# Third edge stage of a graph network: the z rows and their recurrence move into one PSUM bank, and two layers share another

**Profile.** How to read it: one execution, slowest core, us unless ns; L and a number is a source line. 1 busy time by engine, 2 the same in 40 slices (tenths; PEclk the granted TensorE clock), 3 DMA queues, 4 the chain that set the end, 5 groups by cost and what they waited for, 6 DMA issues and landing times. The chain is left out here.

```text
span 12159.1 us, 152891 instructions
## 1 busy us (share of the span) xinstructions
PE 6639.9 (55%) x28883; PEld 4231.1 (35%) x28910; DVE 8076.1 (66%) x17775; ACT 2018.3 (17%) x4394; POOL 9142.6 (75%) x9326
## 2 busy tenths in 40 slices
PE   2000011111110088888888888864767777777775
PEld 2000011111110043343333333333555656665663
DVE  8877467777763357777777777763666666666665
ACT  3111111111111051000000000001333333333332
POOL 7777777777777776777777777777777777777776
PEclk7555555555555588888888888875888888888886
DMA  6444444444444352222222222222222222222221
GB/s 168 122 118 117 114 128 117 117 118 117 117 118 117 94 171 85 74 68 76 68 76 72 68 76 68 72 68 45 72 69 75 72 69 70 70 75 70 71 69 49
DMA packets 746419, 1095.16 MB, mean 90 GB/s; under 512 B 267136, under 2 KB 366991, under 8 KB 744766
## 3 DMA queue, kind: packets, MB, share of 16 engines
q1 hardware_dynamic: 257925, 571.52, 12.9%
q0 software_dynamic: 307920, 288.23, 12.8%
q10 hardware_dynamic: 179944, 229.99, 6.6%
HBM read 535.89 MB, written 553.01 MB: 90 GB/s over the span
## 5 line engine op out<-in xcount | busy, mean ns | idle before, releaser
L143 POOL DMA_INDIRECT g<-in_edge_attr,idxs x3072 | 2955.3, 962 | 938.1 <-issue 857.5
L143 POOL DMA_INDIRECT yg<-ytab,idx x2693 | 2735.3, 1016 | 821.9 <-issue 814.1
L143 POOL DMA_INDIRECT msg<-Y,idx x2775 | 2655.5, 957 | 848.2 <-issue 845.5
L1619 PE MATMUL ps<-x_part,hot 128*128 128x448 bf16 x10500 | 2215.7, 374 | 0.0
L616 DVE SCALAR_TENSOR_TENSOR run<-run,sameD 128x80 f32<-128x80 f32 x3072 | 906.2, 295 | 1323.3 <-DMA g<-in_edge_attr,idxs 877.6
L1619 PEld LDWEIGHTS ps<-x_part,hot 128*128 128x128 bf16 x10500 | 1058.3, 103 | 1310.0 <-issue 488.3
L2086 PE MATMUL ps<-y_part,hot 128*128 128x448 f32 x5376 | 1453.2, 428 | 7.6 <-DVE hot L2275 7.6
L1754 DVE SCALAR_TENSOR_TENSOR run<-run,same,msg 128x64 f32<-128x64 f32 x3125 | 891.3, 285 | 727.8 <-DMA msg<-Y,idx 620.0
L1005 PE MATMUL ps<-hot 128*98 128x128 bf16 x3072 | 373.1, 315 | 1816.8 <-DVE hot L723 1816.8
L2086 PEld LDWEIGHTS ps<-y_part,hot 128*128 128x128 f32 x5376 | 1157.4, 219 | 275.2 <-issue 125.7
L1005 PEld LDWEIGHTS ps<-hot 128*98 128x98 bf16 x3072 | 332.7, 202 | 1857.3 <-DVE hot L723 1857.3
(11 more groups left out here) (418 smaller groups left out, 10795.1 us busy)
## 6 DMA issues: line engine op xcount, KB each, us to landing
R<-run SPq DMA_DIRECT2D x390, 320.0 KB, 2.3
msg<-Y ACTq DMA_DIRECT2D x6400, 0.2 KB
msg<-Y SPq DMA_DIRECT2D x6400, 0.2 KB
R<-run SPq DMA_DIRECT2D x195, 512.0 KB, 3.9
R<-run SPq DMA_DIRECT2D x124, 800.0 KB, 5.6
v<-in_edge_attr ACTq DMA_DIRECT2D x384, 256.0 KB
yg<-ytab SPq DMA_DIRECT2D x6144, 0.1 KB
RA<-runS SPq DMA_DIRECT2D x256, 256.0 KB, 3.0
```

The lines of the kernel that those rows point to most:

```text
L143: eng.indirect_dma_start(out=out, out_offset=None, in_=table, in_offset=bass.IndirectOffsetOnAxis(ap=index, axis=0)).then_inc(sem, 16)
L1619: last = nc.tensor.matmul(psX[:, u, :], hot[:, u, i, :], part[:, i * HB2 * D:(i + 1) * HB2 * D], start=i == 0 and part is parts_x[0], stop ...
```

**Old kernel.**

| what | value |
|---|---|
| median of three runs | 12151.72 us |
| the profiled execution | 12160.96 us, span 12159.1 us |
| GpSimd (POOL) busy over the span | 9142.6 us, 75% |
| VectorE (DVE) busy over the span | 8076.1 us, 66% |
| TensorE (PE) busy over the span | 6639.9 us, 55% |
| ScalarE (ACT) busy over the span | 2018.3 us, 17% |
| first row-by-row fetch of the stage issued at | 8430.02 us |
| gathers of the stage, window 8500 to 11900 us | median 947 ns, longest 1802 ns |
| addition that makes u (L2248), 9600 to 11900 us | 1030 ns |
| granted TensorE clock, 9600 to 10600 us | 0.84 |

**Task.**

```python
row, col = src, dst                        # dst is sorted
m = jnp.concatenate([x[row], x[col], edge_attr_32], axis=1)
h = jnp.maximum(m @ W1 + b1, 0.0)          # 32 features
h = jnp.maximum(h @ W2 + b2, 0.0)
h = h @ W3 + b3
s = segment_sum(h, col);  agg_max = segment_max(h, col)
```

**Modification.** The two SBUF tiles zp (z rows in feature-major order) and two tiles zx (after the scan) go. ScalarE now copies the z rows into the PSUM bank psZ; the scan runs in place there; its last column is copied to a small SBUF tile z_last for the next tile; u is added from psZ. There is one psZ for all tiles, so z rows are put in only when the u of the tile before is made, one tile ahead instead of two. To free the bank, the results of the first and the second layer, which had a bank each (psPre, psMid), share one (psH).

```diff
-        zp, zx = (sb(s, [P, LANES, MSG, SL3]) for s in ("zp", "zx"))
+        z_last = sb("z_last", [P, MSG])
...
-        psT, psPre, psMid = k.ps[:, 0, 0:W], k.ps[:, 2, 0:W], k.ps[:, 4, 0:W]
+        psT, psH = k.ps[:, 0, 0:W], k.ps[:, 2, 0:W]
+        psZ = k.ps[:, 4, 0:W].rearrange("p (f t) -> p f t", t=SL3)
...
             def slot(c, q):                          # TensorE
                 if lags(c, q, 1):
-                    pe.wait_ge(pre_r, n)
+                    pe.wait_ge(mid_r, n)
...
-                if lags(c, q, 1):
-                    pe.wait_ge(mid_r, n)
                 pe.wait_ge(pre_r, n + 1)
-                nc.tensor.matmul(psMid, k.W2e[:, :], h1[:, :], start=True, stop=True).then_inc(mid, 1)
+                nc.tensor.matmul(psH, k.W2e[:, :], h1[:, :], start=True, stop=True).then_inc(mid, 1)
...
             def put_z(c, q):                         # ScalarE
                 act.wait_ge(loaded[q], 32 * c + 32)
-                if lags(c, q, 2):
-                    act.wait_ge(spread_ready, n - 1)
-                act.copy(zp[:, m], zs[:, q, :].rearrange("p (t f) -> p f t", f=MSG)).then_inc(zp_ready, 1)
+                if lags(c, q, 1):
+                    act.wait_ge(u_ready, n)
+                act.copy(psZ, zs[:, q, :].rearrange("p (t f) -> p f t", f=MSG)).then_inc(zp_ready, 1)
...
-                if exists(*after(c, q, 2)):
-                    put_z(*after(c, q, 2))
+                if exists(*after(c, q, 1)):
+                    put_z(*after(c, q, 1))
...
             def spread_z(c, q):                      # VectorE
-                    s.link(v.scalar_tensor_tensor(out=zp[:, m, :, 0], in0=zx[:, 1 - m, :, SL3 - 1], scalar=same[:, q, 0:1],
-                                                  in1=zp[:, m, :, 0], op0=ALU.mult, op1=ALU.add))
-                v.tensor_tensor_scan(out=flat(zx[:, m]), data0=flat(same_x[:, q]), data1=flat(zp[:, m]), initial=0.0,
-                                     op0=ALU.mult, op1=ALU.add).then_inc(spread_ready, 1)
+                    s.link(v.scalar_tensor_tensor(out=psZ[:, :, 0], in0=z_last[:, :], scalar=same[:, q, 0:1],
+                                                  in1=psZ[:, :, 0], op0=ALU.mult, op1=ALU.add))
+                s.link(v.tensor_tensor_scan(out=flat(psZ), data0=flat(same_x[:, q]), data1=flat(psZ), initial=0.0,
+                                            op0=ALU.mult, op1=ALU.add))
+                v.tensor_copy(z_last[:, :], psZ[:, :, SL3 - 1]).then_inc(spread_ready, 1)
...
             def add_z(c, q):                         # VectorE
                 v.tensor_tensor(u[:, m].rearrange("p (t f) -> p t f", f=MSG), yg[:, q].rearrange("p (t f) -> p t f", f=MSG),
-                                zx[:, m].rearrange("p f t -> p t f"), ALU.add).then_inc(u_ready, 1)
+                                psZ.rearrange("p f t -> p t f"), ALU.add).then_inc(u_ready, 1)
```

More of the change, by code:

```diff
@@ L2092, in slot @@
                 if lags(c, q, 1):
-                    pe.wait_ge(pre_r, n)
+                    pe.wait_ge(mid_r, n)
                 pe.wait_ge(turned_c, n + 1)
-                nc.tensor.matmul(psPre, k.W1e[:, :], eaT[:, :], start=True, stop=False)
+                nc.tensor.matmul(psH, k.W1e[:, :], eaT[:, :], start=True, stop=False)
                 pe.wait_ge(u_ready, n + 1)
                 for a in range(0, W, P):
-                    last = nc.tensor.matmul(psPre[:, a:a + P], u[:, m, a:a + P], k.ident[:, :], start=False, stop=a + P == W)
+                    last = nc.tensor.matmul(psH[:, a:a + P], u[:, m, a:a + P], k.ident[:, :], start=False, stop=a + P == W)
                 last.then_inc(pre, 1)
-                if lags(c, q, 1):
-                    pe.wait_ge(mid_r, n)
                 pe.wait_ge(pre_r, n + 1)
-                nc.tensor.matmul(psMid, k.W2e[:, :], h1[:, :], start=True, stop=True).then_inc(mid, 1)
+                nc.tensor.matmul(psH, k.W2e[:, :], h1[:, :], start=True, stop=True).then_inc(mid, 1)
                 if within(*after(c, q, 2)):
@@ L2147, in put_z @@
             def put_z(c, q):
-                n, m = NS3 * c + q, q % LANES
+                n = NS3 * c + q
                 act.wait_ge(loaded[q], 32 * c + 32)
-                if lags(c, q, 2):
-                    act.wait_ge(spread_ready, n - 1)
-                act.copy(zp[:, m], zs[:, q, :].rearrange("p (t f) -> p f t", f=MSG)).then_inc(zp_ready, 1)
+                if lags(c, q, 1):
+                    act.wait_ge(u_ready, n)
+                act.copy(psZ, zs[:, q, :].rearrange("p (t f) -> p f t", f=MSG)).then_inc(zp_ready, 1)
             def widen(c, q):
@@ L2175, in slot @@
                     act.wait_ge(mid, n)
-                act.activation(h1[:, :], psPre, ACT.Relu).then_inc(pre_r, 1)
-                if exists(*after(c, q, 2)):
-                    put_z(*after(c, q, 2))
+                act.activation(h1[:, :], psH, ACT.Relu).then_inc(pre_r, 1)
+                if exists(*after(c, q, 1)):
+                    put_z(*after(c, q, 1))
                 if exists(*after(c, q, NS3)):
@@ L2185, in slot @@
                     act.wait_ge(fin, n)
-                act.activation(h2[:, :], psMid, ACT.Relu, bias=k.b2e[:, 0:1]).then_inc(mid_r, 1)
+                act.activation(h2[:, :], psH, ACT.Relu, bias=k.b2e[:, 0:1]).then_inc(mid_r, 1)
                 if exists(*after(c, q, 2)):
@@ L2200, in _ @@
                 load(0, q)
+            put_z(0, 0)
             for q in range(2):
-                put_z(0, q)
                 widen(0, q)
@@ L2225, in spread_z @@
                 if is_first(c) and q == 0:
-                    s.link(v.tensor_copy(zp[:, m, :, 0], k.zinit[:, :]))
+                    s.link(v.tensor_copy(psZ[:, :, 0], k.zinit[:, :]))
                 else:
                     v.wait_ge(spread_ready, n)
-                    s.link(v.scalar_tensor_tensor(out=zp[:, m, :, 0], in0=zx[:, 1 - m, :, SL3 - 1], scalar=same[:, q, 0:1],
-                                                  in1=zp[:, m, :, 0], op0=ALU.mult, op1=ALU.add))
-                v.tensor_tensor_scan(out=flat(zx[:, m]), data0=flat(same_x[:, q]), data1=flat(zp[:, m]), initial=0.0,
-                                     op0=ALU.mult, op1=ALU.add).then_inc(spread_ready, 1)
+                    s.link(v.scalar_tensor_tensor(out=psZ[:, :, 0], in0=z_last[:, :], scalar=same[:, q, 0:1],
[3 more added lines that the diff above has]
+                v.tensor_copy(z_last[:, :], psZ[:, :, SL3 - 1]).then_inc(spread_ready, 1)
             def add_z(c, q):
                 n, m = NS3 * c + q, q % LANES
-                a, z = 0, steps_of(c, q) * MSG
                 if by_rows(c, q):
```

**After the run.** The kernel needs nearly the same time, 0.48% less.

The changed kernel takes 12087.14 us (median of six runs, 12084.64 to 12095.35) against 12152.27 us for the kernel before in the same measurement: a ratio of 0.9952, 95% interval 0.994 to 0.9963, so 65 us less. The page after shows a span of 12083.5 us against 12159.1; GpSimd is busy 8940.8 us instead of 9142.6, VectorE 8040.3 instead of 8076.1.

A forecast was written before the change was run, and what follows sets the result against it. GpSimd's gathers were taken to bound the third edge stage, with SyncE's fetch loop the limit after the change; 46 us from rounds plus 33 us at the end, 79 us, gave 12073 us, range 12030 to 12120.

The forecast's parts named there:

- The main cause: Third edge stage: VectorE instructions using SBUF alone hold up GpSimd's gathers; z in PSUM cuts a round from 72.6 to 68.8 us.
- most of the gain would not arrive: Third edge stage: of 180 us from freed gathers, only 79 us arrives, as SyncE's row-by-row fetch loop becomes the limit.
- SyncE's loop: Row-by-row fetch of tile 1's column, after the previous tile 1's store: 71.7 us falls to 71.3 through a shorter u addition.
- The sum: Rounds of the third edge stage: the later 30 save 1.3 us each, the first 17 save 0.4, 46 us.
- The end of the stage: After the last fetch, remaining tiles take some 12 us each instead of 18, as GpSimd runs ahead: about 33 us.
- The two terms: Third edge stage: 46 us from its rounds and about 33 us after the last fetch, 79 us in sum.
- The side steps: The z_last copy (0.2 us) and single z bank fall in VectorE's wait for the last layer; the shared layer bank adds no wait.

**Why the prediction was right, and where its terms were off.**

**The main cause holds.** VectorE's z scan and the addition y + z had both inputs in SBUF, and each held up a GpSimd gather that started while it ran. In the trace before, 173 gathers under the scan lost 111 us and 89 under the addition lost 52 us (8600 to 11750 us, against 944 ns each); a gather took 1015 ns in the mean. With z in a PSUM bank none is held, and the mean is 944 ns. With the row-by-row fetch started as soon as y + z of its tile is made, so that it no longer limits, the kernel before took 12165.1 us and the changed one 11958.7 us, with rounds of four tiles of 72.8 and 68.8 us.

The page "SBUF — State Buffer" of the Trainium skill, section "Who interferes with whom", states that a DVE instruction with two SBUF inputs contends with a GpSimd instruction that reads SBUF. The traces agree: 1.72 us for a gather under such a scan, 0.95 us under a scan that reads PSUM, and with both inputs in SBUF and the result in PSUM still up to 1.90 us. The same section reports a probe in which tensor_copy appeared to stall DMA and tensor_tensor did not; for the indirect gathers here the measurement decides: under the two-input addition, a tensor_tensor, they took up to 1.80 us.

**That most of the gain would not arrive was right.** SyncE fetches one column row by row, 48.4 us of issuing, and may begin only after the previous tile has been stored. After the change these fetches start 71.68 us apart in the whole stage, VectorE waits for them 48 times, 863 us in all, and GpSimd falls in with that pace (134.8 us of waits for indices). With the fetch started when y + z is made, nothing else changed, the time went from 12087 us to 11958.7 us. As ratios to the kernel before these are 0.9952 and 0.9854. So 65 us arrived, where the same change gave 206 us with the fetch out of the way in both kernels; 180 us had been forecast for that.

**The step that was mis-sized: SyncE's loop.** The prediction had it fall from 71.7 to 71.3 us, since an addition 0.4 us shorter lies on it; it stayed at 71.68. The addition did shrink, from 1.02 to 0.69 us in this chain, and the last layer starts sooner after it. The chain of one round before and one after, from the timelines:

```profile
9338.02 1.02 DVE L2248 TENSOR_TENSOR u<-yg,zx 128x512 f32<-128x512 f32 x1 [8.13 <-DMA yg<-ytab]
...
9348.24 1.96 PE L2110 MATMUL ps<-W3e,h 128*128 128x128 f32 x8
...
9353.59 1.98 ACT L2169 COPY run<-sums 128x1024 f32<-128x1024 f32 x1 [2.33 <-DVE sums L2267]
...
9359.61 5.52 SPq L165 DMA_DIRECT2D yg<-ytab  x17
```

```profile
10047.68 0.69 DVE L2247 TENSOR_TENSOR u<-yg,ps 128x512 f32<-128x512 f32 x1 [17.81 <-DMA yg<-ytab]
10048.42 2.07 PE L2099 MATMUL ps<-ident,u 128*128 128x128 f32 x8 [17.85 <-DVE u L2247]
...
10052.27 5.47 PE L2087 MATMUL ps<-y_part,hot 128*128 128x448 f32 x14
...
10057.58 1.95 PE L2109 MATMUL ps<-W3e,h 128*128 128x128 f32 x8
...
10062.91 1.98 ACT L2168 COPY run<-sums 128x1024 f32<-128x1024 f32 x1 [2.32 <-DVE sums L2266]
...
10069.45 2.63 SPq L165 DMA_DIRECT2D yg<-ytab  x8
```

From the addition to the last layer: 10.22 us before, 9.90 after. From the copy to the first row fetched: 6.02 us before, 6.54 after. What the first gave, SyncE's own way from the store to the fetch took back, 21.6 against 21.8 us in all. It is so in the mean of rounds 4 to 16 too, with 10.26 and 9.81 us, and 6.03 and 6.46 us. With the shared layer bank alone the way from the addition to the last layer was already 9.93 us, with an addition of 1.02 us, and the 6.03 us were 6.04, but the fetch took 48.7 us instead of 48.5, and the round was again 71.67 us. So it isn't shown that the shorter addition gave all of the first gain, and what costs the extra time in SyncE stays open.

The sum took the first 17 rounds at 71.7 us before and as worth 0.4 us each. They were 71.4 us in the mean before and lost 4.5 us in all; the other 30 gave 1.0 us each and not 1.3: 25 us, where the sum had 46.

**How much of these 25 us is due to z in PSUM isn't shown.** They are the difference of two single executions. In the one profiled execution of the kernel with the shared bank alone, z in SBUF and gathers of 1001 ns, first and last fetch are as close as after the change (3368.0 and 3369.0 us, 3393.9 before); only 11 us were lost under its additions, where the kernel before lost 52. GpSimd with its gathers held and SyncE's loop are so near each other (72.7 and 71.7 us) that it may rest on the phase of the gathers which of them is the limit. That z in PSUM gave more than this is shown by the times: ratio 0.9952 (0.994 to 0.9963) with z in PSUM, 1.001 (0.9994 to 1.0027) with the shared bank alone. In the profiles that difference lies behind the last fetch, 131.9 us to the last copy to run against 158.4.

**The end of the stage gave a little more than forecast:** 40 us against 33. GpSimd is ahead when the last row fetch is done, and the last tiles follow 10 to 12 us apart, where most were 17 to 21 us apart before. The two terms sum to 65 us against the 79 predicted, 12087 against 12073 us; the second miss, 7 us, hid a third of the first, 21 us.

**The side steps held.** That the copy of the last z column, 191 ns, and the single z bank would cost nothing in the chain fits the trace: the scan and the copy end at 10055.7 us and the last layer starts at 10057.6. The shared bank of the two layers, alone, gave a ratio of 1.001 (0.9994 to 1.0027).

**What to carry to other kernels.**

Before costing a change to an engine off the critical path, look at single instructions of the engine that is on it: a few of 1.7 us among many of 0.95 point to another engine, and their start times name the instruction. Moving one of the two inputs to PSUM freed the gathers here, without a shorter scan. Then list every loop in the round with its own length, here 72.6 and 71.7 us: a gain on the first is worth no more than the distance to the second, plus what the lead is worth at the end. Where two loops lie 1 us apart, one profile of each kernel doesn't tell what a change did between them.

**What the runs showed of the hardware that I had not expected.**

A held gather loses the rest of the VectorE instruction less about 0.1 us: starting 0.1 us into an addition of 1.03 us it took 1.75 us, 0.5 us in 1.35 us, 0.8 us in 1.05 us. A gather that started 0.1 us ahead of the addition took 0.95 us, and the addition was not held either. Only where the two started within 0.05 us of each other was the addition a little longer, 1050 to 1091 ns, against 1016 to 1048 in all other cases. So what such an overlap costs rests on the phase: the scan with both inputs in SBUF cost 0.64 us a tile in the kernel before, and 0.10 us in one where the fetch was early and z was added from PSUM; the addition cost 0.30 us a tile in the kernel before, and 0.06 us in the one with the shared bank alone.

TensorE waits 17.85 us for u once a round after the change, and is slow behind it: the 14 products that find the y rows take 5.47 us there and 3.11 us a tile later. The granted clock of both stretches, after:

```profile
10048.00:10060.00 12.00, 10.89 (x38) 8.91 (x39) 7.73 (x15) 3.32 (x7) 7.21 (x8) 0.64 0.51 171
10064.00:10070.00 6.00, 5.28 (x26) 4.13 (x26) 5.62 (x11) 4.23 (x7) 4.48 (x6) 1.00 0.63 188
```

(start and end us, length, busy us and count of PE, PEld, DVE, ACT and POOL, granted clock, DMA share, GB/s.) A mean of 0.64 is a stretch mostly at the lower of the two levels, 1.2 of 2.4 GHz. The page "TensorE: Matmul & The Clock Gate" of the Trainium skill, section "Part 1: The HAM clock gate", has this as the clock of an array that was idle; by that, the trace agrees. Here it sits inside SyncE's loop: a loop that makes TensorE wait also makes its own chain longer, by about 4 us of the 71.7 if I add the three products on the chain (2.07 for 1.16, 2.07 for 1.13, 5.47 for 3.11 us), an upper bound, as their waits overlap in part.
